# Softmax sums of self-attention: a full-tile reciprocal, or a trip by DMA through a 128x8 tile

## The chip, the cores and the metric

The kernel runs on one core of a Trainium2 chip. The metric is the device time of one execution, in microseconds (us), smaller being better. Before the change the median of three runs is 255.16 us (255.13 to 256.3).

## The reference

One post-norm decoder layer in float32 on x of shape (2, 256, 256):

```
x = layernorm(x + self_attention(x))       # latent q/k/v, half of q and k rotated, 16 heads of 16
x = layernorm(x + cross_attention(x, ctx)) # 16 heads, 512 context rows of 64
x = layernorm(x + moe(x))                  # 8 experts, top 2, and a shared expert
```

The change is in self-attention only:

```
scores = einsum("bhqd,bhkd->bhqk", q, k) / sqrt(16)
attn = softmax(scores)                     # exponentials divided by their sum over k
out = einsum("bhqk,bhkd->bhqd", attn, v)
```

The kernel divides after the product with v: it computes exp(scores) times [v, 1], which gives the undivided output rows and, as one row more, the sum of the exponentials, and multiplies the output by one over the sum.

## The kernel before, in words

Each engine has an instruction stream of its own, written out by hand, and streams wait for each other only by semaphores; an engine works strictly in its own order, so a wait holds back all that is behind it. DMAs from the SP queue are such a stream too.

Self-attention works on eight groups (NGRP): group i is batch i // 4 and four heads. One loop of nine iterations (`for i in range(NGRP + 1)`, four slots j = 0 to 3 each) is software-pipelined: in iteration i

- TensorE computes in slots 0 and 2 the scores of group i for their row maxima (L587), DVE reduces them to `mneg` (L1361, one reduction a slot) and splits the maximum into two parts (L1372 to L1376). The next scores wait for the reduction, since they use the same two banks of PSUM;
- TensorE turns the maxima of group i - 1 into rows (L599), DVE adds them to the queries `QS` (L1383);
- TensorE computes the transposed scores of group i - 2 (L613) and ScalarE their exponentials (L1100), in slots 0 and 2;
- in slot 2 TensorE multiplies the exponentials of group i - 3 with [v, 1] (L629), and ScalarE copies the result to `CT` (L1141). Head h of the group has partitions 32h to 32h + 15 for its output, and partition 32h + 16 holds its row of 256 sums;
- in slot 0 group i - 4 is normalised: TensorE multiplies CT with the 0/1 matrix `sel` (L639), which copies each head's row of sums to its 32 partitions, ScalarE copies that out of PSUM to `sums` (L1107), DVE takes the reciprocal of the 128x256 tile (L1332) and multiplies CT with it into `CN` (L1335).

Into the same loop are woven products of cross-attention's weights: steps E, G, M (L681, L694, L709) up to iteration 5, and U (L719) in iterations 6 to 8, copied out by ScalarE (L1127). In iteration 7, slots 2 and 3, the output projection of batch 0 (L647) uses CN of groups 0 to 3; DVE adds the residual (L1344) and takes the norm's statistics. In iteration 8 DVE applies the norm (L1354), TensorE transposes the result (L655), ScalarE copies it to x1T (L1145). Then cross-attention begins with its queries (L791). Groups 5, 6 and 7 are normalised in the first three turns of the cross-attention loop. SP has issued all its loads by 27 us and then waits until it stores the output (`y`, L331). GpSimd adds the output bias to x_nat (L393) and computes the norms' reciprocal roots.

Of the kernel before, what the change touches and what calls it, by code (L numbers as in the profile page):

```python
# [42 lines left out]
NGRP = 2 * NQUAD  # L43
ALAG = 2
PK = 776
LATE_STACKS = [(0, 3), (1, 0), (1, 1), (1, 2)]


# [20 lines left out]
def decoder_layer(nc, xT_in, pk_in, rope_in, spread_in, wE_in, wcT_in, wq_in, bv_up, xn_in, bo, wop_in, wu_in, sh_in,  # L69
                  kv_in, w13_in, w2_in, out):  # L70
    stack = ExitStack()
    with stack:
# [44 lines left out]
        bias_d = pk[:, 768:769]  # L117
        bias_u = pk[:, 769:773]
        one_rows = pk[:, 773:774]


        early = ExitStack()
# [7 lines left out]
        CN = sb("CN", [P, NQUAD, T], scope=early)  # L130
        sums = sb("sums", [P, SEQ], scope=early)
        rcp = sb("rcp", [P, SEQ], scope=early)
        sb("behind_dense", [P, 13 * T - 2 * NQUAD * T - 2 * SEQ], scope=early)
        V1 = sb("V1", [P, NT, NH, 32], scope=early)
        WoPT = sb("WoPT", [P, 4, D], scope=early)
        sel = sb("sel", [P, P], scope=early)
# [96 lines left out]
        pv_done = sem("pv_done")  # L233
        ct_sb = sem("ct_sb")
        sum_ps = sem("sum_ps")
        sums_sb = sem("sums_sb")
        rcp_sb = sem("rcp_sb")
        cn_sb = sem("cn_sb")
        E_ps = sem("E_ps")
        E_out = sem("E_out")  # L240
# [60 lines left out]
        @block.sync  # L301
        def _(sp):
            sp.dma_start(xT[:], xT_in).then_inc(ld_x, 16)
            sp.dma_start(pk[:], pk_in).then_inc(ld_pk, 16)
            sp.dma_start(spread_f[:], spread_in).then_inc(ld_spread, 16)
            sp.dma_start(rope[:], rope_in).then_inc(ld_rope, 16)

            def product_weights(g):
                pairs, hs = slice(2 * g, 2 * g + 2), slice(4 * g, 4 * g + 4)
                sp.dma_start(wE[:, pairs, :], wE_in[:, pairs, :]).then_inc(ld_wg[g], 16)  # L310
                sp.dma_start(wcT[:, hs], wcT_in[:, hs]).then_inc(ld_wg[g], 16)
                sp.dma_start(wq[:, hs, :], wq_in[:, hs, :]).then_inc(ld_wg[g], 16)

            product_weights(0)
            sp.dma_start(bv_row[:], bv_up.rearrange("(a n) -> a n", a=1).broadcast_to([P, D])).then_inc(ld_bv, 16)
            product_weights(1)
            product_weights(2)
            product_weights(3)
            sp.dma_start(x_nat[:], xn_in).then_inc(ld_xn, 16)
            sp.dma_start(bo_row[:], bo.rearrange("(a n) -> a n", a=1).broadcast_to([P, D])).then_inc(ld_bo, 16)  # L320
            sp.dma_start(WoPT[:], wop_in).then_inc(ld_wop, 16)
            sp.wait_ge(kv_rot, 10)
            for g in range(4):
                hs = slice(4 * g, 4 * g + 4)
                sp.dma_start(wu[:, hs, :], wu_in[:, hs, :]).then_inc(ld_wu[g], 16)
            sp.dma_start(sh[:], sh_in).then_inc(ld_sh, 16)

            out_rows = out.rearrange("b (u p) d -> p (b u) d", p=P)
            for t in range(NT):
                sp.wait_ge(norm_sb[2], t + 1)  # L330
                sp.dma_start(out_rows[:, t, :], y[:, t, :]).then_inc(stored, 16)  # L331
            sp.wait_ge(stored, 16 * NT)
# [3 lines left out]
        def _(pool):  # L336
# [36 lines left out]
            for b in range(2):  # L373
# [12 lines left out]
            g.affine_select(out=sel[:].rearrange("p (g r) -> p g r", g=4), in_=sel[:].rearrange("p (g r) -> p g r", g=4),  # L386
                            pattern=[[-32, 4], [0, 32]], compare_op=ALU.not_equal, fill=1.0,
                            base=-HD, channel_multiplier=1).then_inc(consts, 1)

            pool.wait_ge(ld_bo, 16)  # L390
            pool.wait_ge(ld_xn, 16)
# [110 lines left out]
        def _(pe):  # L502
# [115 lines left out]
            def attn_pv(i):  # L618

                b, g = i // NQUAD, i % NQUAD  # L620
                pe.wait_ge(exp_sb, 4 * i + 4)
                if i == 0:
                    pe.wait_ge(kvT_sb, 4)
                    pe.wait_ge(kvT_lo, 2)
                if i >= 1:
                    pe.wait_ge(sums_sb, i)
                for kc in range(2):
                    for hh in range(4):
                        mm = pe.matmul(ps[32 * hh:32 * hh + 32, 4, 0:SEQ], V1[:, 2 * b + kc, 4 * g + hh, :],  # L629
                                       probs[:, i % 2, hh, kc * SEQ:(kc + 1) * SEQ], start=(kc == 0), stop=(kc == 1),  # L630
                                       tile_position=(0, 32 * hh))
                mm.then_inc(pv_done, 1)

            def attn_sum(i):
                b, g = i // NQUAD, i % NQUAD
                if i == 0:
                    pe.wait_ge(consts, 7)
                pe.wait_ge(ct_sb, i + 1)
                pe.matmul(ps[:, 4, SEQ:2 * SEQ], sel[:], CT[:, g, b * SEQ:(b + 1) * SEQ], start=True, stop=True).then_inc(sum_ps, 1)  # L639

            def attn_proj(t, o, gs):

# [84 lines left out]
            for i in range(NGRP + 1):  # L727
                for j in range(4):
                    if i < NGRP and j % 2 == 0:
                        attn_max(i, j // 2)  # L730
                    if i >= ALAG and j % 2 == 0:
                        attn_exp(i - ALAG, j // 2)
                    if i >= 1 and j == 0:
                        attn_maxT(i - 1)
                    if (i, j) == (0, 2):
                        values(2)
                    if (i, j) in LATE_STACKS:
                        late_stack(LATE_STACKS.index((i, j)))
                    if i == 1:
                        if j == 0:  # L740
                            pe.wait_ge(v_sb, 2)
                        keep_busy(8 if j == 0 else 3, 4)
                    if i >= ALAG + 2 and j == 0:
                        attn_sum(i - ALAG - 2)
                    if i >= ALAG + 1 and j == 2:
                        attn_pv(i - ALAG - 1)
                    if i in (2, 3) and j == 1:
                        context_T(i - 2)
                    for step, p in PRODUCTS.get((i, j), []):
                        if step == "E":  # L750
                            step_E(p)
                        elif step == "M":
                            step_M(p)
                        else:
                            step_G(p)
                    if i == 6 and j == 1:
                        pe.wait_ge(E_out, NPAIR)
                        step_U(0, bank(5))
                    if i == 7 and j == 1:
                        pe.wait_ge(U_out, 1)  # L760
                        step_U(1, bank(5))
                    if i == 7 and j == 2:
                        pe.wait_ge(G_out, NPAIR)
                        attn_proj(0, ps[:, 6, 0:D], range(NQUAD))
                    if i == 7 and j == 3:
                        pe.wait_ge(U_out, 2)
                        attn_proj(1, ps[:, 5, 0:D], range(NQUAD))
                    if i == 8 and j < 2:
                        if j == 0:
                            pe.wait_ge(max_sb, 2 * NGRP)  # L770
                        step_U(2 + j, bank(j))
                    if i == 8 and j >= 2:
                        normed_T(0, x1, j - 2, 8 - j)

# [68 lines left out]
            def xpv(n, kc):  # L845
# [1 line left out]
                b = n // NPAIR  # L847
                pe.wait_ge(xexp_sb, NKC * n + kc + 1)
                if kc == 0 and n < 2:
                    pe.wait_ge(sums_sb, NGRP)  # L850
                if kc == 0 and n >= 2:
                    pe.wait_ge(ctxn_sb, n - 1)
                for hh in range(2):
# [209 lines left out]
        def _(act):  # L1063
# [38 lines left out]
            def attn_sums_out(i):  # L1102

                act.wait_ge(sum_ps, i + 1)
                if i >= 1:
                    act.wait_ge(rcp_sb, i)
                a.activation(sums[:], ps[:, 4, SEQ:2 * SEQ], ACT.Copy).then_inc(sums_sb, 1)  # L1107

            def step_E(p):
# [41 lines left out]
            for i in range(NGRP + 1):  # L1151
                for j in range(4):
# [5 lines left out]
                        stack_out(1, 5, slice(4, 6), 2)  # L1158
                    if i >= ALAG and j % 2 == 0:
                        attn_exp(i - ALAG, j // 2)  # L1160
                    if i >= ALAG + 2 and j == 0:
                        attn_sums_out(i - ALAG - 2)
                    if i >= ALAG + 1 and j == 2:
                        attn_ct(i - ALAG - 1)
# [107 lines left out]
        def _(dve):  # L1272
# [48 lines left out]
            def context_lo(b):  # L1321
                ks = slice(b * LK, (b + 1) * LK)
                dve.wait_ge(kvT_sb, 2 * b + 1)
                v.tensor_tensor(KA[DC:P, ks], ps[DC:P, 4, :], KA[DC:P, ks].bitcast(F32), ALU.subtract).then_inc(kvT_lo, 1)

            def attn_norm(i):

                b, g = i // NQUAD, i % NQUAD
                dve.wait_ge(sums_sb, i + 1)
                if i >= 1:  # L1330
                    dve.wait_ge(cn_sb, i)
                v.reciprocal(rcp[:], sums[:]).then_inc(rcp_sb, 1)  # L1332
                dve.wait_ge(rcp_sb, i + 1)
                c = slice(b * SEQ, (b + 1) * SEQ)
                v.tensor_tensor(CN[:, g, c], CT[:, g, c], rcp[:], ALU.mult).then_inc(cn_sb, 1)  # L1335

            def norm_stats(k, t, src, base):
# [47 lines left out]
            for i in range(NGRP + 1):  # L1385
                for j in range(4):
# [11 lines left out]
                        stack_out(1, 6, slice(6, 8))  # L1398
                    if i < NGRP and j == 2:
                        max_split(i)  # L1400
                    if i >= ALAG + 2 and j == 0:
                        attn_norm(i - ALAG - 2)
                    if i in (2, 3) and j == 1:
                        context_lo(i - 2)
                    if i == NGRP - 1 and j >= 2:
# [2 lines left out]
                        norm_stats(0, j - 2, ps[:, 8 - j, 0:D], x_nat)  # L1408
                    if i == NGRP and j >= 2:
                        norm_apply(0, j - 2, x1)  # L1410

            def query_lo(n):
                for hh in range(2):
# [74 lines left out]
            for n in range(NUNIT + LAG + 2):  # L1488
# [15 lines left out]
                if n < NUNIT:  # L1504
                    xmax(n, 2)
                if n < 3:
                    attn_norm(NGRP - 3 + n)
                if n < NUNIT:
                    xmax(n, 3)
                    xmax_split(n)  # L1510
# [149 lines left out]
```

## Time and profile before

| | |
|---|---|
| median of three runs | 255.16 us |
| the profiled execution's own time | 255.44 us |
| its span, first to last instruction | 253.7 us |
| mean granted TensorE clock over the span | 0.993 of full |
| busy, by engine | PE 238.6, DVE 194.2, ACT 120.6, POOL 119.8 us |
| iterations 4 to 8 of the self-attention loop | 45.5 to 76.6 us |

The profile is of one execution. Times are us from the start of the span unless marked ns. PE is TensorE's matmuls, PEld its weight loads, DVE VectorE, ACT ScalarE, POOL GpSimd, SP the queue that issues DMAs. L1332 is line 1332 of the kernel. Ends of matmuls are modelled: a group can start before the end that is given for the one ahead of it.

### The profile page before, as it was taken

The page shows a single profiled execution, that of the slowest core. Times are in us where ns is not written, and L with a number is a line of the kernel's source. Part 1 is how long each engine was busy: PE and PEld are TensorE (multiplying, and loading weights), DVE is VectorE, ACT ScalarE, POOL GpSimd, SP SyncE. Part 2 cuts the span into 40 slices and gives each one's busy share as a digit, 9 for nine tenths or more (in the row PEclk, how much of TensorE's full clock was granted, in tenths as well). Part 3 has the DMA queues.
Part 4 walks back from the last instruction along what each step waited for, and adds up shares of the span by engine and source line. Part 5 has one row for each costly group of instructions (what it writes and reads, how often), then busy time and mean ns, then how long its engine had stood idle before and what let it go on. Part 6 is the DMA issues. An engine that isn't in the chain of part 4 may idle for free.

```text
span 253.7 us, 4411 instructions
## 1 busy us (share of the span) xinstructions
PE 238.6 (94%) x1581; PEld 172.7 (68%) x1581; DVE 194.2 (77%) x348; ACT 120.6 (48%) x253; POOL 119.8 (47%) x170
## 2 busy tenths in 40 slices
PE   7989999978999999999899999999999999999991
PEld 4468797755656557675667776668776777778870
DVE  1377578799874899769889999995857895886685
ACT  2555358655566355454366554454344434513360
POOL 7297300000025528757666666784465646502353
PEclk9999999999999999999999999999999999999997
DMA  6999970000000660000000000000000000000002
GB/s 240 331 268 264 402 281 0 4 1 3 0 3 1 123 125 3 0 0 0 4 0 0 4 0 0 4 0 0 3 0 0 0 4 0 0 3 0 0 3 83
DMA packets 4501, 13.66 MB, mean 54 GB/s; under 512 B 513, under 2 KB 1281, under 8 KB 4353
## 3 DMA queue, kind: packets, MB, share of 16 engines
q1 hardware_dynamic: 4048, 11.29, 13.8%
q0 software_dynamic: 432, 2.10, 3.8%
q8 instruction: 13, 0.21, 0.4%
q14 instruction: 8, 0.06, 0.1%
HBM read 14.43 MB, written 0.52 MB: 59 GB/s over the span
## 4 chain that ended last, share of the span: by engine, by line
PE 70%; DVE 16%; DMA 5%; issue 2%; ACT 2%; SPq 2%; POOL 1%; POOLq 0%
PE ps L854 10%; PE ps L807 6%; PE ps L868 5%; PE ps L834 5%; PE ps L835 5%; PE ps L808 5%; DMA wq<-in_wq 5%; PE ps L791 5%; DVE rcp L1332 3%; PE ps L934 3%; PE ps L647 3%; DVE mneg L1361 3%; PE ps L841 2%; DVE xmneg L1423 2%; PE ps L709 2%
## 5 line engine op out<-in xcount | busy, mean ns | idle before, releaser
L1195 ACT ACTIVATE probs<-ps 128x512 f32<-128x512 f32 x64 | 38.0, 597 | 57.0 <-PE ps L835 56.0
L1423 DVE TENSOR_REDUCE xmneg<-ps 128x1 f32<-128x512 f32 x64 | 43.1, 688 | 18.0 <-PE ps L808 17.7
L454 POOL TENSOR_TENSOR psums<-psums,probs 128x512 f32<-128x512 f32 x32 | 41.2, 1287 | 11.2 <-ACT probs L1195 8.5
L450 POOL TENSOR_TENSOR psums<-probs 128x512 f32<-128x512 f32 x16 | 20.5, 1281 | 34.2 <-ACT probs L1195 22.6
L807 PE MATMUL ps<-KA,QA 128*128 128x512 f32 x64 | 30.1, 470 | 2.1 <-DVE xmneg L1423 2.1
L854 PE MATMUL ps<-probs,kv_dup 128*64 128x256 f32 x256 | 31.1, 385 | 0.0
L1441 DVE RECIPROCAL xrcp<-ps 128x256 f32<-128x256 f32 x16 | 28.0, 1751 | 1.1 <-PE ps L841 1.0
L1361 DVE TENSOR_REDUCE mneg<-ps 128x4 f32<-128x1024 f32 x16 | 19.6, 1224 | 9.5 <-PE ps L587 9.1
L834 PE MATMUL ps<-QA,KA 128*128 128x512 f32 x64 | 26.0, 406 | 0.0
L398 POOL TENSOR_TENSOR rstd<-mv,eps_col 128x1 f32<-128x1 f32 x12 | 2.3, 188 | 49.5 <-DVE mv L1349 49.2
L835 PE MATMUL ps<-QB,KB 68*128 68x512 f32 x64 | 25.4, 397 | 0.0
L808 PE MATMUL ps<-KB,QB 68*128 68x512 f32 x64 | 25.3, 395 | 0.0
L854 PEld LDWEIGHTS ps<-probs,kv_dup 128*64 128x64 f32 x256 | 17.0, 136 | 11.2 <-ACT probs L1195 3.0
L1100 ACT ACTIVATE probs<-ps 128x512 f32<-128x512 f32 x32 | 17.3, 593 | 10.6 <-PE ps L613 10.5
L807 PEld LDWEIGHTS ps<-KA,QA 128*128 128x128 f32 x64 | 12.0, 188 | 11.8 <-DVE xmneg L1423 5.8
L791 PE MATMUL ps<-x1T,M_sb 128*128 128x256 f32 x64 | 16.4, 380 | 0.5 <-ACT x1T L1145 0.5
L868 PE MATMUL ps<-U_sb,ctxn 128*128 128x256 f32 x64 | 16.5, 380 | 0.2 <-DVE ctxn L1446 0.2
L1187 ACT ACTIVATE QA<-ps 64x256 fp32r<-64x256 f32 x32 | 12.1, 378 | 8.8 <-PE ps L791 8.4
L1416 DVE TENSOR_TENSOR QB<-ps,QA 64x256 fp32r<-64x256 f32 x32 | 13.3, 416 | 3.7 <-ACT QA L1187 3.2
L1223 ACT ACTIVATE QB<-ps,own_rows 4x256 fp32r<-4x256 f32 x32 | 13.1, 455 | 4.9 <-PE ps L818 4.6
L834 PEld LDWEIGHTS ps<-QA,KA 128*128 128x128 f32 x64 | 12.1, 190 | 3.3 <-issue 0.8
L1332 DVE RECIPROCAL rcp<-sums 128x256 f32<-128x256 f32 x8 | 14.0, 1748 | 0.3 <-ACT sums L1107 0.2
(163 smaller groups left out, 464.1 us busy)
## 6 DMA issues: line engine op xcount, KB each, us to landing
wu<-in_wu SPq DMA_DIRECT2D x4, 640.0 KB, 9.8
wq<-in_wq SPq DMA_DIRECT2D x4, 512.0 KB, 13.9
wcT<-in_wcT SPq DMA_DIRECT2D x4, 384.0 KB, 12.6
wE<-in_wE SPq DMA_DIRECT2D x4, 320.0 KB, 11.5
w13T<-in_w POOLq DMA_DIRECT2D x1, 1024.0 KB, 7.8
x1T<-in_xT SPq DMA_DIRECT2D x1, 512.0 KB, 3.7
kvp<-in_kv POOLq DMA_DIRECT2D x1, 512.0 KB, 6.1
x_nat<-in_xn SPq DMA_DIRECT2D x1, 512.0 KB, 19.6
```

The lines of the kernel that those rows point to most:

```text
L454: g.tensor_tensor(psums[:, s, :], psums[:, s, :], probs[:, s, kc, :], ALU.add).then_inc(xadd_sb, 1)
L791: mm = pe.matmul(ps[:, query_bank(n), 0:SEQ], M_sb[:, c, p, :], x1T[:, c, b * SEQ:(b + 1) * SEQ], start=(c == 0), stop=(c == 1))
L807: pe.matmul(o, QA[:, s, hh, q], KA[:, b * LK:(b + 1) * LK], start=True, stop=False)
L808: pe.matmul(o, QB[:, s, hh, q], KB[:, b * LK:(b + 1) * LK], start=False, stop=True).then_inc(xmax_ps, 1)
L834: pe.matmul(o, KA[:, k0:k0 + P], QA[:, s, :, :], start=True, stop=False)
L835: pe.matmul(o, KB[:, k0:k0 + P], QB[:, s, :, :], start=False, stop=True).then_inc(xexp_ps, 1)
L854: mm = pe.matmul(ps[DC * hh:DC * hh + DC, 4 + n % 2, 0:SEQ], kv_dup[:, NKC * b + kc, 0, :], probs[:, n % 2, kc, hh * SEQ:(hh + 1) * SEQ], ...
L868: mm = pe.matmul(o, ctxn[:, p, t * P:(t + 1) * P], U_sb[:, p, :], start=(p == 0 and t < 2), stop=(p == NPAIR - 1))
L1195: a.activation(probs[:, n % 2, kc, :], ps[:, 2 + u % 2, :], ACT.Exp).then_inc(xexp_sb, 1)
L1361: v.tensor_reduce(mneg[:, i % 2, :, 2 * pr:2 * pr + 2].rearrange("p u h -> p h u"), ps[:, 0:2, :].rearrange("p h (u k) -> p h u k", u=2), ...
L1423: v.tensor_reduce(xmneg[:, n % 4, qt, hh:hh + 1], ps[:, u % 2, :], AX.X, ALU.max, negate=True).then_inc(xmax_sb, 1)
L1441: v.reciprocal(xrcp[:, n % 2, :], ps[:, 4 + n % 2, SEQ:2 * SEQ]).then_inc(xrcp_sb, 1)
```

## The change

For groups 0, 1, 2 and 4 (`TURNED`) the sums leave CT as four rows of 256 by one DMA, which spreads them over 128 partitions x 8; DVE takes the reciprocal of that 128x8 tile; a second DMA brings it back as four rows of 256 into the tile `rcp_rows`, whose other rows GpSimd has set to zero. TensorE's product with `sel`, now of `rcp_rows`, copies each row to its head's partitions in PSUM, and DVE multiplies CT with that directly. ScalarE's copy is gone for these groups. The four DMAs each way are on the SP queue. In the loop TensorE's product moves from slot 0 to the end of slot 3 of the same iteration, the reciprocal to slot 1 and the multiply to the end of slot 3. Groups 3, 5, 6 and 7 (`DIRECT`) go as before, in their old places. Waits are renumbered for the two kinds. The diff, its core:

```diff
@@ sync
+            def sums_to_cols(k):
+                i = TURNED[k]
+                b, g = i // NQUAD, i % NQUAD
+                sp.wait_ge(ct_sb, i + 1)
+                if k >= 2:
+                    sp.wait_ge(rcp_sb, k - 1)
+                sp.dma_start(sum_cols[:, k % 2, :], CT[HD:P:32, g, b * SEQ:(b + 1) * SEQ]).then_inc(cols_in[k % 2], 16)
+
+            def cols_to_rows(k):
+                sp.wait_ge(rcp_sb, k + 1)
+                if k == 0:
+                    sp.wait_ge(rows_zero, 1)
+                if k >= 2:
+                    sp.wait_ge(sum_ps, TURNED[k - 2] + 1)
+                sp.dma_start(rcp_rows[HD:P:32, k % 2, :], rcp_cols[:, k % 2, :]).then_inc(rows_in[k % 2], 16)
+
+            for k in range(len(TURNED)):
+                sums_to_cols(k)
+                cols_to_rows(k)
@@ gpsimd
+            pool.wait_ge(stack_ps, 6)
+            g.memset(rcp_rows[:], 0.0).then_inc(rows_zero, 1)
@@ tensor, attn_pv
-                    pe.wait_ge(sums_sb, i)
+                    pe.wait_ge(ct_sb, i)
+                if i - 1 in DIRECT:
+                    pe.wait_ge(sums_sb, DIRECT.index(i - 1) + 1)
+                elif i >= 2:
+                    pe.wait_ge(cn_sb, i - 1)
@@ tensor
+            def attn_rcp(i):
+
+                k = TURNED.index(i)
+                if k == 0:
+                    pe.wait_ge(consts, 7)
+                pe.wait_ge(rows_in[k % 2], 16 * (k // 2 + 1))
+                if i >= 1:
+                    pe.wait_ge(cn_sb, i)
+                pe.wait_ge(ct_sb, i + 2)
+                pe.matmul(ps[:, 4, SEQ:2 * SEQ], sel[:], rcp_rows[:, k % 2, :], start=True, stop=True).then_inc(sum_ps, 1)
...
-                    if i >= ALAG + 2 and j == 0:
+                    if i - ALAG - 2 in DIRECT and j == 0:
                         attn_sum(i - ALAG - 2)
...
+                    if i >= ALAG + 2 and j == 3 and i - ALAG - 2 in TURNED:
+                        attn_rcp(i - ALAG - 2)
@@ scalar
-                    if i >= ALAG + 2 and j == 0:
+                    if i - ALAG - 2 in DIRECT and j == 0:
                         attn_sums_out(i - ALAG - 2)
@@ vector
+            def attn_recip(i):
+
+                k = TURNED.index(i)
+                dve.wait_ge(cols_in[k % 2], 16 * (k // 2 + 1))
+                if k >= 2:
+                    dve.wait_ge(rows_in[k % 2], 16 * (k // 2))
+                v.reciprocal(rcp_cols[:, k % 2, :], sum_cols[:, k % 2, :]).then_inc(rcp_sb, 1)
+
             def attn_norm(i):
...
+                dve.wait_ge(sum_ps, i + 1)
+                v.tensor_tensor(CN[:, g, c], CT[:, g, c], ps[:, 4, SEQ:2 * SEQ], ALU.mult).then_inc(cn_sb, 1)
...
-                    if i >= ALAG + 2 and j == 0:
-                        attn_norm(i - ALAG - 2)
+                    if i >= ALAG + 2 and j == 1 and i - ALAG - 2 in TURNED:
+                        attn_recip(i - ALAG - 2)
+                    if i - ALAG - 2 in DIRECT and j == 0:
+                        attn_norm_direct(i - ALAG - 2)
...
+                    if i >= ALAG + 2 and j == 3 and i - ALAG - 2 in TURNED:
+                        attn_norm(i - ALAG - 2)
```

`attn_norm_direct` is the old `attn_norm` with its counts for the groups in `DIRECT`.

## Rows read from the trace of the kernel before

**Rows 1.** The page, part 1: busy us (share of the span) and instructions of each engine.
```profile
PE 238.6 (94%) x1581; PEld 172.7 (68%) x1581; DVE 194.2 (77%) x348; ACT 120.6 (48%) x253; POOL 119.8 (47%) x170
```

**Rows 2.** The page, part 2: busy tenths of the DMA engines, 40 slices of 6.34 us.
```profile
DMA  6999970000000660000000000000000000000002
```

**Rows 3.** Chain in order of time, 10 to 120 us: start, us, what.
```profile
47.84 1.67 DVE rcp L1332
...
59.19 1.67 DVE rcp L1332
```

**Rows 4.** Timeline of PE: start us, us, line, count, [idle before <- releaser].
```profile
49.91 1.06 PE L694 MATMUL ps<-resid,wcT 96*128 96x64 f32 x8
51.15 0.50 PE L587 MATMUL ps<-KS,QS 48*128 48x256 f32 x4 [0.18 <-DVE mneg L1361]
...
54.64 1.10 PE L709 MATMUL ps<-resid,wq 128*128 128x64 f32 x8
56.83 0.50 PE L587 MATMUL ps<-KS,QS 48*128 48x256 f32 x4 [1.08 <-DVE mneg L1361]
...
57.99 0.60 PE L639 MATMUL ps<-CT,sel 128*128 128x256 f32 x2
58.51 1.08 PE L719 MATMUL ps<-wu 128*64 128x256 f32 x8
...
62.50 0.50 PE L587 MATMUL ps<-KS,QS 48*128 48x256 f32 x4 [1.23 <-DVE mneg L1361]
...
67.09 3.69 PE L647 MATMUL ps<-WoPT,CN 128*128 128x256 f32 x16
...
71.64 0.60 PE L639 MATMUL ps<-CT,sel 128*128 128x256 f32 x2
72.17 1.95 PE L719 MATMUL ps<-wu 128*64 128x256 f32 x16
...
76.66 1.99 PE L791 MATMUL ps<-x1T,M_sb 128*128 128x256 f32 x8 [0.53 <-ACT x1T L1145]
```

**Rows 5.** Timeline of DVE, same columns.
```profile
47.75 1.74 DVE L1332 RECIPROCAL rcp<-sums 128x256 f32<-128x256 f32 x1
...
51.33 0.17 DVE L1375 COPY mpad<-mhi 128x8 f32<-128x8 f32 x1
...
53.43 1.74 DVE L1332 RECIPROCAL rcp<-sums 128x256 f32<-128x256 f32 x1
55.21 0.42 DVE L1335 TENSOR_TENSOR CN<-CT,rcp 128x256 f32<-128x256 f32 x1
...
69.16 0.42 DVE L1344 TENSOR_TENSOR resid<-ps,x_nat 128x256 f32<-128x256 f32 x1 [0.55 <-PE ps L647]
...
250.97 0.55 DVE L1354 TENSOR_SCALAR y<-ps,mv,rstd 128x256 f32<-128x256 f32 x1 [0.24 <-POOL rstd L400]
```

**Rows 6.** The instructions of tile y: ns min/median/max, first and last start.
```profile
L331 SPq DMA_DIRECT2D out<-y x4: 332/340/371, 248.3 to 251.5; - x4
...
DMA to landing us min/median/max: 1.7/1.7/1.8
```

**Rows 7.** DMA view of 251 to 253.7 us: packets, MB, share of 16 engines.
```profile
q1 hardware_dynamic: 288, 0.26, 28.3%
```

**Rows 8.** The page, part 6: DMA issues, size and us to landing.
```profile
x1T<-in_xT SPq DMA_DIRECT2D x1, 512.0 KB, 3.7
```

**Rows 9.** Timeline of ACT, columns as in rows 4.
```profile
43.66 0.38 ACT L1141 ACTIVATE CT<-ps 128x256 f32<-128x256 f32 x1
...
54.78 0.38 ACT L1141 ACTIVATE CT<-ps 128x256 f32<-128x256 f32 x1
...
61.34 0.38 ACT L1141 ACTIVATE CT<-ps 128x256 f32<-128x256 f32 x1
...
75.95 0.66 ACT L1145 ACTIVATE x1T<-ps 128x256 f32<-128x256 f32 x2
```

**Rows 10.** Timeline of POOL, same columns.
```profile
29.32 2.78 POOL L393 TENSOR_TENSOR x_nat<-x_nat,bo_row 128x256 f32<-128x256 f32 x4 [4.80 <-DMA bo_row<-in_bo]
```

More of the change, by code:

```diff
@@ L45 @@
 PK = 776
+TURNED = [0, 1, 2, 4]
+DIRECT = [3, 5, 6, 7]
 LATE_STACKS = [(0, 3), (1, 0), (1, 1), (1, 2)]
@@ L119, in decoder_layer @@
         one_rows = pk[:, 773:774]
+        sum_cols = sb("sum_cols", [P, 2, NE])
+        rcp_cols = sb("rcp_cols", [P, 2, NE])
         early = ExitStack()
@@ L132, in decoder_layer @@
         rcp = sb("rcp", [P, SEQ], scope=early)
-        sb("behind_dense", [P, 13 * T - 2 * NQUAD * T - 2 * SEQ], scope=early)
+        rcp_rows = sb("rcp_rows", [P, 2, SEQ], scope=early)
+        sb("behind_dense", [P, 13 * T - 2 * NQUAD * T - 4 * SEQ], scope=early)
         V1 = sb("V1", [P, NT, NH, 32], scope=early)
@@ L235, in decoder_layer @@
         sum_ps = sem("sum_ps")
+        rows_zero = sem("rows_zero")
         sums_sb = sem("sums_sb")
+        cols_in = [sem(f"cols_in{k}") for k in range(2)]
         rcp_sb = sem("rcp_sb")
+        direct_sb = sem("direct_sb")
+        rows_in = [sem(f"rows_in{k}") for k in range(2)]
         cn_sb = sem("cn_sb")
@@ L634, in attn_sum @@
             def attn_sum(i):
+                if i - 1 in DIRECT:
+                    pe.wait_ge(sums_sb, DIRECT.index(i - 1) + 1)
+                else:
+                    pe.wait_ge(cn_sb, i)
                 b, g = i // NQUAD, i % NQUAD
-                if i == 0:
-                    pe.wait_ge(consts, 7)
                 pe.wait_ge(ct_sb, i + 1)
                 pe.matmul(ps[:, 4, SEQ:2 * SEQ], sel[:], CT[:, g, b * SEQ:(b + 1) * SEQ], start=True, stop=True).then_inc(sum_ps, 1)
+            def attn_rcp(i):
[4 more added lines that the diff above has]
+                if i >= 1:
+                    pe.wait_ge(cn_sb, i)
+                pe.wait_ge(ct_sb, i + 2)
+                pe.matmul(ps[:, 4, SEQ:2 * SEQ], sel[:], rcp_rows[:, k % 2, :], start=True, stop=True).then_inc(sum_ps, 1)
             def attn_proj(t, o, gs):
@@ L849, in xpv @@
                 if kc == 0 and n < 2:
-                    pe.wait_ge(sums_sb, NGRP)
+                    pe.wait_ge(sums_sb, len(DIRECT))
                 if kc == 0 and n >= 2:
@@ L1104, in attn_sums_out @@
                 act.wait_ge(sum_ps, i + 1)
-                if i >= 1:
-                    act.wait_ge(rcp_sb, i)
+                if i != DIRECT[0]:
+                    act.wait_ge(direct_sb, DIRECT.index(i))
                 a.activation(sums[:], ps[:, 4, SEQ:2 * SEQ], ACT.Copy).then_inc(sums_sb, 1)
@@ L1324, in context_lo, with attn_norm_direct @@
                 v.tensor_tensor(KA[DC:P, ks], ps[DC:P, 4, :], KA[DC:P, ks].bitcast(F32), ALU.subtract).then_inc(kvT_lo, 1)
+            def attn_recip(i):
[4 more added lines that the diff above has]
+                v.reciprocal(rcp_cols[:, k % 2, :], sum_cols[:, k % 2, :]).then_inc(rcp_sb, 1)
             def attn_norm(i):
                 b, g = i // NQUAD, i % NQUAD
[L1329 to L1333, printed above, removed]
-                c = slice(b * SEQ, (b + 1) * SEQ)
+                c = slice(b * SEQ, (b + 1) * SEQ)
+                dve.wait_ge(sum_ps, i + 1)
+                v.tensor_tensor(CN[:, g, c], CT[:, g, c], ps[:, 4, SEQ:2 * SEQ], ALU.mult).then_inc(cn_sb, 1)
+            def attn_norm_direct(i):
+                b, g = i // NQUAD, i % NQUAD
+                c = slice(b * SEQ, (b + 1) * SEQ)
+                k = DIRECT.index(i)
+                dve.wait_ge(sums_sb, k + 1)
+                if k >= 1:
+                    dve.wait_ge(cn_sb, DIRECT[k - 1] + 1)
+                v.reciprocal(rcp[:], sums[:]).then_inc(direct_sb, 1)
+                dve.wait_ge(direct_sb, k + 1)
                 v.tensor_tensor(CN[:, g, c], CT[:, g, c], rcp[:], ALU.mult).then_inc(cn_sb, 1)
@@ L1506, in _ @@
                 if n < 3:
-                    attn_norm(NGRP - 3 + n)
+                    attn_norm_direct(NGRP - 3 + n)
                 if n < NUNIT:
```

## The prediction

> **What bounds the kernel now.** I read the busy shares first. TensorE (PE) is busy 94% of the span and VectorE (DVE) 77% [rows 1]; such shares average over stages, so the place of the change has to be read in order of time. The DMA line of the 40 slices comes next: from the seventh slice on (38 us) the DMA engines are idle but for the two slices from 82 to 95 us [rows 2], so the new transfers, all between 44 and 72 us, meet no traffic. Then the chain of waits in order of time. The reciprocal of groups 0, 1 and 2 stands on it with 1.67 us each (three such pieces) [rows 3]. Last the timelines of DVE, PE and ScalarE (ACT) over self-attention. I call "iteration i" the i-th turn of the self-attention loop; group i is normalised in iteration i + 4. Iterations 4, 5, 6 and 7 begin on PE with the L587 matmuls. Iterations 5, 6 and 7 start at 51.15, 56.83 and 62.50 us, so the period is 5.68 and then 5.67 us. PE idled 0.18, 1.08 and 1.23 us just before these starts, waiting for the second maximum of the iteration on DVE [rows 4], which stands behind the reciprocal. So DVE sets the period there, but PE lies close behind: what can be gained is PE's idle time, not DVE's saved time.
>
> **What the change removes.** Groups 0, 1, 2 and 4 lose a 1.74 us reciprocal each [rows 5]; in its place comes one on 128x8. The nearest row is a 128x8 copy, 0.17 us [rows 5]. Scaled by size the old one gives 1.74 x 8/256 = 0.05, so 0.05 to 0.2 covers it; I take 0.18. The multiply now reads PSUM: the 128x256 add with a PSUM operand takes 0.42 us, as does the multiply today [rows 5]: no cost. DVE thus sheds about 1.56 us per turned group, 6.2 us in all. ACT sheds four copies of the sums; it only matters in iteration 8 (below). The sel matmul stays one per group but moves from j = 0 to j = 3, now with a new wait for a DMA. It takes 0.52 us of PE (57.99 to 58.51) [rows 4].
>
> **What the change adds: the latency L of a DMA.** The path is ct_sb, SP, DMA, 128x8 reciprocal, SP, DMA, matmul. No small SBUF-to-SBUF transfer is in the trace. The nearest row is a store of y, 128 pieces of 1 KB from the same SP queue: 1.7 us from issue to landing (1.8 at most) [rows 6]; the last one's issue begins at 251.5, where DVE ends its tile (250.97 + 0.55) [rows 5, 6]. In the last 2.7 us, with two stores, 288 packets took 28.3% of 16 engines x 2.7 us = 12.2 us [rows 7]; without the 32 tiny ones that is about 0.048 us a packet, or 0.38 us for the eight of one engine. So about 1.3 us of the 1.7 is latency whatever the size. From below, pieces of 32 B that cost nothing: L = 1.3. From above, the 3.7 us of the 512 KB x1T load [rows 8]. I take 1.72, the row it is nearest to.
>
> First leg: CT of group 0 ends at 44.04 (43.66 + 0.38) [rows 9], its reciprocal could start at 47.75 [rows 5]: 3.7 us of cover. For group 2, CT ends 4.0 us after the start of iteration 5 (54.78 + 0.38 - 51.15) [rows 9], and the reciprocal comes 2.28 us after that of iteration 6 (53.43 - 51.15): 3.2 us of cover with the new period of 4.96. So the first leg is free up to L = 3.2; beyond that DVE stalls at the reciprocal and the second maximum behind it, and PE's next L587, go late. SP holds nothing else until the stores of y.
>
> Second leg: the reciprocal starts 2.28 us into an iteration, ends at 2.46, and the rows land at 2.46 + L = 4.18. The queue behind PE's wait is L587 of the next iteration, for which DVE's first maximum waits; whatever this wait costs, all lose.
>
> **The sum, by iterations.**
> - Iteration 4: PE has only 0.18 us idle. L694 starts at 49.91 and lasts 1.06, less 0.07 of overlap with the next group: 50.90. The rows would be there at 47.93 + 1.72 = 49.65. The moved matmul ends at 51.42 and L587 starts then rather than at 51.15: 0.27 lost. The slot that it leaves at j = 0 gives nothing back, since L587 at j = 2 waits for the first maximum.
> - Iteration 5: L709 starts at 54.64 and takes 0.94 without a wait behind it (1.10 by the row less 0.16 of overlap): it ends 4.43 into the iteration; the rows are there at 4.18. The matmul ends at 4.95. Against 5.68: 0.73 gained.
> - Iteration 6: 0.52 of the sel matmul goes from in front of L719 [rows 4]. The new matmul also waits for CT of group 3, ending at 61.72 now (61.34 + 0.38), 4.89 into the iteration; that moves up by 0.52 to 4.37 [rows 9]. With 0.05 for the wait the matmul runs from 4.42 to 4.94; against 5.67: 0.73 gained.
> - Iteration 7: group 3 is normalised directly, as now; the projection still starts when CN is done, 4.59 after the start (67.09 - 62.50) [rows 4]: 0.
> - Iteration 8: the sel matmul at 71.64 goes from in front of L719 at 72.17 [rows 4]; U, the last exponentials, CT and the two x1T copies (75.95, 0.66 us) [rows 9] follow 0.52 earlier, and the query at 76.66 waits for them. The matmul of group 4 comes back behind the transposes, in the 0.53 us which PE idled before the query. It is just covered: 0.52 gained.
>
> Sum: 0.27 lost and 0.73 + 0.73 + 0.52 gained = 1.71 us. What is late next is PE itself in iterations 4 and 5, ACT in 6 and 8. The last group of direct reciprocals, all of cross-attention and the experts come behind it and only shift. GpSimd's new memset waits for the sixth stack and pushes the bias adds, now at 29.32 to 32.1 us, by some 3 us; DVE needs them at 69.16 [rows 5, 10]: nothing.
>
> The profiled execution took 255.44 us, of which 253.7 are span and 1.7 lie around it; it gives 253.7 after. The median of the runs shown is 255.16, 0.3 lower, and from it I forecast 253.5 us.
>
> **A rule of the skill against a row.** The store row says 1.7 us for L [rows 6]. The Trainium skill, DMA: Bandwidth & Descriptors, section "Anatomy of one DMA", gives about 2.0 us of fixed cost for GpSimd's path, most of it the receipt of the write. By that the second leg would end 0.03 to 0.06 late in iterations 5 and 6 and the gain would be about 1.6 us: the row decides and nothing changes.
>
> **The rivals.**
> 1. *The pieces are dear.* One side of each transfer has only four rows. If the four rows set how it is shared out, four engines carry 32 pieces each, and at the 0.048 us of a 1 KB piece this takes 1.54 us in place of 0.38: L = 2.86. Each of iterations 5 and 6 then gains 5.68 - 2.98 - L = -0.16 (2.98 is 2.46 for the rows' start plus 0.52 of matmul), iteration 4 stays at 0.27 lost, iteration 8 gives 0.52: in all -0.07, so 255.2 us. L between 2.0 and 2.86 gives 5.65 - 2L. For it: no row shows a transfer with so few rows. Against: a 32 B piece moves a 32nd of the bytes. By the Trainium skill, same page, section "Why a DMA increments its semaphore by 16 and not by 1", the number of engines is the largest up to 16 that divides the slowest dimension of both sides, here four; it speaks for the sharing, not for the price of a piece, and no trace here shows it.
> 2. *The round trip replaces the reciprocal, slower than before.* Place: PE's wait before the moved matmul, in every turned iteration. It decides from L = 2.82, where 5.65 - 2L is zero. Above 2.95 iteration 4 loses too, and iteration 8 above some 2.85, so the sum is 11.45 - 4L. At the upper bound of 3.7 us that is -3.35: 258.5 us. For: the 3.7 us row. Against: that load carries 512 KB, ours 4 KB.
> 3. *More than PE's order allows on paper.* If iteration 4 hides the matmul (PE's modelled ends are late by 0.2 to 0.3) the gain is 2.0 to 2.2: 253.1 us.
> 4. *It does not do what it says*: the waits in front of PE's matmuls, now several each, and the lost prefetch of weights cost 0.1 to 0.2 us in each of eight places, of which half is on the path. Gain 1.0: 254.2 us.
>
> **How the numbers follow.** Forecast, gain 1.3 to 2.0 (253.1 to 253.9): 0.48. Rival 3: 0.10. Rival 4, gain 0.7 to 1.3: 0.18. Rival 1, gain -0.5 to 0.7: 0.16. Rival 2, beyond that: 0.08. The bound for faster or slower is 0.5%, 1.28 us: faster 0.48 + 0.10 and 0.02 of rival 4 = 0.60; slower 0.06; same 0.34. The range, 252.9 to 255.4, holds the first three and most of rival 1.
>
> **What would show it.** In the trace after: starts of L587 about 4.95 us apart from iteration 5 on, with no idle before the moved matmul in iterations 4 and 5 (if it waits for rcp_rows there, L is over 1.97); L587 of iteration 5 later than now by 0.3; DVE idle between the split and the multiply; landing of rcp_rows and sum_cols at 1.5 to 2.0 us; the query 1.7 us earlier, and that difference kept to the end. Wrong if PE's wait for the rows is the largest new row, or if the gain up to the query is lost again in cross-attention.

## The result: 0.5% faster, as forecast in kind, three quarters of the forecast in size

| | before | after |
|---|---|---|
| median of the runs | 255.46 us | 254.27 us |
| lowest run | 255.13 us | 253.71 us |
| span of the profiled execution | 253.7 us | 252.3 us |
| ratio after to before, 95% interval | | 0.9951, [0.9937, 0.9965] |

The medians are over all 20 runs of each kernel; the ratio leaves out the few that took over 1.5% longer than the fastest. The ratio is a gain of 1.25 us (0.9 to 1.6), the profile shows 1.4; forecast were 1.7 us and 253.5 us. The measured time lies in the range. But 1.25 us is 0.49%, a hair short of the 0.5% from which the prediction speaks of "faster" (chance 0.60; "same" had 0.34), and it falls into the interval of rival 4 (gain 0.7 to 1.3, chance 0.18), not into that of the forecast (1.3 to 2.0).

The page of the changed kernel, part 1 (busy us and share; compare rows 1):

```profile
PE 239.6 (95%) x1581; PEld 173.0 (69%) x1581; DVE 188.9 (75%) x348; ACT 119.4 (47%) x249; POOL 120.5 (48%) x171
```

DVE lost 5.3 us of work, ACT 1.2; the kernel gained 1.4. (Between the start of iteration 4 and the query, DVE's busy time fell from 27.35 to 20.73 us, of which the four reciprocals are 6.2 as forecast; ahead of iteration 4 this profile has 0.9 us more of it than the one before.) How the gain arises is read from PE's timeline over the iterations (columns as in rows 4; line numbers have moved: L587 is now L619, L613 L645, L599 L631, L629 L665, L639 for the turned groups L689, L694 L744, L709 L759, L719 L769, L791 L843):

```profile
45.39 0.50 PE L619 MATMUL ps<-KS,QS 48*128 48x256 f32 x4
...
47.21 0.51 PE L619 MATMUL ps<-KS,QS 48*128 48x256 f32 x4 [0.49 <-DVE mneg L1429]
...
49.83 1.06 PE L744 MATMUL ps<-resid,wcT 96*128 96x64 f32 x8
50.72 0.65 PE L689 MATMUL ps<-rcp_rows,sel 128*128 128x256 f32 x2
51.30 0.50 PE L619 MATMUL ps<-KS,QS 48*128 48x256 f32 x4
...
53.13 0.50 PE L619 MATMUL ps<-KS,QS 48*128 48x256 f32 x4 [0.50 <-DVE mneg L1429]
...
54.80 1.10 PE L759 MATMUL ps<-resid,wq 128*128 128x64 f32 x8
55.74 0.65 PE L689 MATMUL ps<-rcp_rows,sel 128*128 128x256 f32 x2
56.32 0.50 PE L619 MATMUL ps<-KS,QS 48*128 48x256 f32 x4
...
56.99 0.66 PE L631 MATMUL ps<-ident,mpad 128*128 128x128 f32 x4
57.57 1.08 PE L769 MATMUL ps<-wu 128*64 128x256 f32 x8
...
60.92 0.67 PE L689 MATMUL ps<-rcp_rows,sel 128*128 128x256 f32 x2 [0.59 <-ACT CT L1193]
61.52 0.51 PE L619 MATMUL ps<-KS,QS 48*128 48x256 f32 x4
...
69.73 0.51 PE L645 MATMUL ps<-QS,KS 50*128 50x256 f32 x4
...
75.25 1.99 PE L843 MATMUL ps<-x1T,M_sb 128*128 128x256 f32 x8
```

"The query" is the first matmul of cross-attention, L843 here. Take the starts of the iterations (45.39, 51.30, 56.32, 61.52, 69.73 and the query at 75.25) and of the kernel before (45.47, then [rows 4]; iteration 8 at 70.71): the differences are the durations in the first two columns of this table. The third is the prediction's, the rest belong to experiments below. Iterations that an edit doesn't touch agree within 0.02 us from profile to profile (iteration 7 lasts 8.21 in all seven), so differences of a few hundredths can be read.

| iteration, us | before | after | forecast | e1 | e4 | e5 | e6 | e7 |
|---|---|---|---|---|---|---|---|---|
| 4 | 5.68 | 5.91 | 5.95 | 5.42 | 5.42 | 5.44 | 5.43 | 5.68 |
| 5 | 5.68 | 5.02 | 4.95 | 4.53 | 5.38 | 5.03 | 4.53 | 5.02 |
| 6 | 5.67 | 5.20 | 4.94 | 4.54 | 5.20 | 5.20 | 5.01 | 5.20 |
| 7 | 8.21 | 8.21 | 8.21 | 8.21 | 8.21 | 8.21 | 8.21 | 8.21 |
| 8, to the query | 5.95 | 5.52 | 5.43 | 5.95 | 5.52 | 5.52 | 5.52 | 5.52 |
| sum | 31.19 | 29.86 | 29.48 | 28.65 | 29.73 | 29.40 | 28.70 | 29.63 |

PE's idle time ahead of iterations 5, 6 and 7 (0.18, 1.08 and 1.23 us) [rows 4] is gone from there. In its place stand 0.50 us for the first maximum in iterations 4 and 5 (the slot that the sel matmul left), and 0.59 us for CT in iteration 6. Iterations 4 to 6, where DVE was relieved, gained 0.90 us together; the 0.43 of iteration 8 has another source: its sel matmul now stands where PE was idle before the query, as the prediction had it. From the query to the end of the span it is 177.0 us before and 177.0 after: nothing was given back in cross-attention. (The rest of the 1.4 is 0.08 us by which iteration 4 starts earlier.)

DVE's side of iteration 5 (start us, us, idle before):

```profile
51.85 1.23 DVE L1429 TENSOR_REDUCE mneg<-ps 128x4 f32<-128x1024 f32 x1
52.99 0.68 DVE L1451 TENSOR_TENSOR QS<-ps,QS 128x512 fp32r<-128x512 f32 x1
53.59 0.19 DVE L1384 RECIPROCAL rcp_cols<-sum_cols 128x8 f32<-128x8 f32 x1
53.70 1.20 DVE L1429 TENSOR_REDUCE mneg<-ps 128x4 f32<-128x1024 f32 x1
...
56.43 0.42 DVE L1391 TENSOR_TENSOR CN<-CT,ps 128x256 f32<-128x256 f32 x1 [1.04 <-PE ps L689]
```

The 128x8 reciprocal takes 0.19 us (forecast 0.18), the multiply with its PSUM operand 0.42 as forecast, and DVE idles 1.04 us for PE where it used to be full [rows 5]. It no longer holds up PE's next iteration; PE still waits 0.50 us within iterations 4 and 5 for DVE's first maximum.

The trip itself, in the DMA view of the window in which group 0's sums go out (40 slices of 0.075 us; the copy is issued at 44.00):

```profile
DMA  0000000000000000000222000000000000040000
...
DMA packets 133, 0.01 MB, mean 4 GB/s; under 512 B 132, under 2 KB 132, under 8 KB 132
...
q1 hardware_dynamic: 132, 0.00, 2.0%
```

The pieces move in slices 19 to 21 (the first is 0), 1.3 to 1.6 us after the issue; what is before is latency. There are 132 packets on the queue, 128 pieces and four more. The stores of y had 16 more for 128 (288 for two) [rows 7]. So four engines took part, each with one packet more; the busy share of 2 tenths in slices 19 to 21 fits four of 16. By the Trainium skill, DMA: Bandwidth & Descriptors, section "Why a DMA increments its semaphore by 16 and not by 1", the number is the largest up to 16 that divides 4 and 128. The trace agrees. The price that rival 1 put on it did not come: 2.0% of 16 engines x 3 us is 0.96 us, or 7 ns a packet in place of 48, so 32 pieces cost an engine some 0.25 us. (The return leg of group 2, 58.7 to 61.7 us, has 2.4% for 132 packets, 9 ns each.)

### The profile page after: what moved, and what is told of

It is laid out like the page before. It is cut to its first block, busy times and chain, and to the rows that moved or that the text cites. A ratio compares the mean times of both kernels' runs of the same rounds, so it can differ in the third digit from the quotient of the medians.

```text
span 252.3 us, 4422 instructions
## 1 busy us (share of the span) xinstructions
PE 239.6 (95%) x1581; PEld 173.0 (69%) x1581; DVE 188.9 (75%) x348; ACT 119.4 (47%) x249; POOL 120.5 (48%) x171
## 4 chain that ended last, share of the span: by engine, by line
PE 81%; DVE 12%; ACT 2%; issue 2%; POOL 1%; POOLq 0%
PE ps L906 10%; PE ps L859 6%; PE ps L920 5%; PE ps L886 5%; PE ps L887 5%; PE ps L860 5%; PE ps L843 4%; PE ps L759 3%; PE ps L986 3%; PE ps L540 3%; PE ps L697 3%; PE ps L744 3%; PE ps L619 3%; PE ps L893 2%; DVE xmneg L1495 2%; PE ps L665 2%
## 5 line engine op out<-in xcount | busy, mean ns | idle before, releaser
L843 PE MATMUL ps<-x1T,M_sb 128*128 128x256 f32 x64 | 16.4, 380 | 0.0
L1269 ACT ACTIVATE sil<-ps 128x256 f32<-128x256 f32 x18 | 6.9, 384 | 15.0 <-PE ps L986 14.3
```

The source lines that it names most:

```text
L843: mm = pe.matmul(ps[:, query_bank(n), 0:SEQ], M_sb[:, c, p, :], x1T[:, c, b * SEQ:(b + 1) * SEQ], start=(c == 0), stop=(c == 1))
```

## The experiments

Each kernel is compared with runs of the kernel before on the same chip. The place of the query relative to the start of iteration 4 tells more than the medians, since most gains here are smaller than the spread of the times.

**e1: DVE's relief without any move.** The question: how much was there to be had?

```diff
 (kernel before)
+                if i in [0, 1, 2, 4]:
+                    v.tensor_tensor(CN[:, g, c], CT[:, g, c], sums[:], ALU.mult).then_inc(cn_sb, 1)
+                    return
                 v.reciprocal(rcp[:], sums[:]).then_inc(rcp_sb, 1)
...
-                    act.wait_ge(rcp_sb, i)
+                    act.wait_ge(cn_sb, i)
```

> The kernel before with the reciprocals of groups 0, 1, 2 and 4 left out and nothing else moved: CT is multiplied by the sums, so the division of these groups is missing. Theory A (DVE's reciprocal set the period, and the new place of the sel matmul gives part of the relief back): iterations 4, 5 and 6 shrink by PE's idle time of the kernel before, 0.18 + 1.08 + 1.23 = 2.5 us, iteration 8 by nothing; span 251.2, a gain of 2.5 us against 1.4 in the changed kernel. Theory B (DVE's relief brings only what the changed kernel gained, the placement costs nothing): gain 1.0 to 1.5 us, span 252.2 to 252.7.

Measured: 252.84 us, ratio 0.9877 [0.983, 0.9924], span 251.2. Iterations 4 to 6 gave 0.26, 1.15 and 1.13 us, iterations 7 and 8 nothing: theory A, and B is out. The reciprocals were worth 2.5 us, so the changed kernel gains 1.2 us less than they alone would give. Over iterations 4 to 6 it is 0.90 against 2.54; 0.43 comes back in iteration 8, which e1 leaves as it was.

**e2: the changed kernel without the trip.** Is it the DMAs that cost them?

```diff
 (changed kernel)
-            for k in range(len(TURNED)):
-                sums_to_cols(k)
-                cols_to_rows(k)
...
-                pe.wait_ge(rows_in[k % 2], 16 * (k // 2 + 1))
+                pe.wait_ge(rows_zero, 1)
...
-                    if i >= ALAG + 2 and j == 1 and i - ALAG - 2 in TURNED:
-                        attn_recip(i - ALAG - 2)
```

> The changed kernel without its eight DMAs and 128x8 reciprocals: the moved matmuls read the rows that GpSimd set to zero, so the output of groups 0, 1, 2 and 4 is zero. Everything else is in its place. Theory A (the trip is wholly hidden): span 252.3 as with the trip, within 0.1 us; the matmul of iteration 6 still waits for CT, iterations 4, 5 and 6 stay at 5.9, 5.0 and 5.2 us. Theory C (the wait for the rows is what made iteration 6 longer than forecast, or the small DMAs disturb other work): 0.2 us or more faster, iteration 6 at 4.95.

Measured: 254.41 us, ratio 0.9942 [0.9921, 0.9962], span 252.6. Its PE timeline is the changed kernel's: the query comes 29.86 us after the start of iteration 4 in both, and iteration 6 still waits. The row of that wait:

```profile
60.87 0.67 PE L685 MATMUL ps<-rcp_rows,sel 128*128 128x256 f32 x2 [0.59 <-ACT CT L1189]
```

Theory A; C is out, the trip costs nothing where it stands, though the span is not within 0.1 us of 252.3 as A had it. (In the changed kernel the weight load of this matmul is listed as waiting 1.05 us for the DMA; with no DMA the matmul starts at the same place, so that label misleads.) The 0.3 us more of its span arises behind the query, 177.4 us to the end; why is not shown.

**e3: two hops in the second leg.** Would PE feel a longer trip, and how long is one?

```diff
 (changed kernel)
-                sp.dma_start(rcp_rows[HD:P:32, k % 2, :], rcp_cols[:, k % 2, :]).then_inc(rows_in[k % 2], 16)
+                sp.dma_start(mid_cols[:, k % 2, :], rcp_cols[:, k % 2, :]).then_inc(mid_in[k % 2], 16)
+                sp.wait_ge(mid_in[k % 2], 16 * (k // 2 + 1))
+                sp.dma_start(rcp_rows[HD:P:32, k % 2, :], mid_cols[:, k % 2, :]).then_inc(rows_in[k % 2], 16)
```

> The changed kernel with the second leg made of two DMAs one behind the other (through another 128x8 tile); results unchanged. Theory A with a latency of about 1.8 us a hop: rows arrive 3.6 to 3.7 us after the reciprocal, at 6.1 into the iteration; iterations 4, 5 and 6 become about 6.7 us each (now 5.9, 5.0, 5.2) and the query of iteration 8 comes 0.6 us later: 4.5 to 4.8 us slower than the changed kernel, span 257, slower than the kernel before by 3. If a hop is only 1.3 us: 1 to 1.5 us slower than the changed kernel. Theory D (PE would be idle anyway, the wait is not on the path): within 0.5 us of the changed kernel.

Measured: 263.85 us, ratio 1.0312 [1.025, 1.0374], span 261.4. D is out: the wait is on the path. Iterations 4 and 5 last 6.66 and 6.62 us, as the 1.8 us a hop had it, but the whole is 9 us slower than the changed kernel, not 4.8: iteration 6 lasts 8.51 us (6.7 expected), iteration 7 9.78 (8.21) and iteration 8 7.19 (6.1). SP's timeline (start, us to issue) over iterations 5 and 6:

```profile
54.76 0.51 SPq L353 DMA_DIRECT2D mid_cols<-rcp_cols  x1
56.46 0.54 SPq L355 DMA_DIRECT2D rcp_rows<-mid_cols  x1
...
61.38 0.51 SPq L353 DMA_DIRECT2D mid_cols<-rcp_cols  x1
64.44 0.54 SPq L355 DMA_DIRECT2D rcp_rows<-mid_cols  x1
```

PE's timeline, its longest wait:

```profile
66.23 1.22 PE L693 MATMUL ps<-rcp_rows,sel 128*128 128x256 f32 x2 [3.35 <-DMA rcp_rows<-mid_cols]
```

Two stretches of 2 us by engine (busy us of PE, PEld, DVE, ACT, POOL, then the granted clock, DMA share, GB/s):

```profile
54.00:56.00 2.00, 1.92 (x16) 1.24 (x20) 1.90 (x4) 0.86 (x3) 0.00 (x0) 0.55 0.02 1
...
68.00:70.00 2.00, 2.00 (x12) 1.55 (x10) 1.54 (x2) 1.08 (x2) 0.00 (x0) 0.50 0.00 0
```

Each second hop is issued when the first has landed: 1.70 us in iteration 5, but 3.06 in iteration 6 and 2.9 in iteration 8. That is 2.6 us of the excess.

And the granted clock, seen in slices of half a microsecond, was 0.50 (the 1.2 GHz level) from 54.5 to 57.5 us (the 0.55 is a mean with the part before), after PE had idled 0.50, 0.57 and 0.50 us in the 7 us ahead, and again from 64.5 to 71, from within the 3.35 us wait on. Iteration 7, which has no trip of its own on the path, took 9.78 us in place of 8.21; in iteration 5 the low clock cost nothing to be seen, since PE waited for the rows anyway. A long wait of PE can thus cost twice. All four runs of this kernel have a lower mean clock (0.967 to 0.976) than the 23 runs of the kernel before beside them (0.980 to 0.995), so the loss is not that of one execution. But idle time alone doesn't tell when the clock falls: the kernel before idled 1.08 and 1.23 us and had 1.00 from 44 to 78 us, and e3 itself has 1.00 behind its wait of 1.66 us in iteration 8.

Rival 2 of the prediction is real as a mechanism; its formula, 11.45 - 4L, gave a loss of 3.0 us for L = 3.6 and the kernel lost 7.7, since it knew neither the clock nor the long hops.

**e4: group 0's matmul in the next idle slot.** Can the 0.50 us for the first maximum take it up?

```diff
 (changed kernel, tensor; likewise attn_norm(0) on vector, ahead of max_rows)
+                    if (i, j) == (ALAG + 3, 0):
+                        attn_rcp(0)
...
-                    if i >= ALAG + 2 and j == 3 and i - ALAG - 2 in TURNED:
+                    if i > ALAG + 2 and j == 3 and i - ALAG - 2 in TURNED:
```

> The changed kernel with the sel matmul and the multiply of group 0 moved on by one slot, from the end of iteration 4 to slot 0 of iteration 5, behind the maxima's transposes, where PE idles 0.50 us for DVE's first maximum. Theory A (PE's order sets the period): iteration 4 falls from 5.9 to 5.33 and iteration 5 stays within 0.1 of 5.02: 0.5 us faster than the changed kernel, span 251.8. Theory E (the matmul costs PE the same wherever it stands, or DVE's multiply in front of the added maxima takes it back): iteration 5 grows by 0.4 to 0.6, span 252.3.

Measured: 254.2 us, ratio 0.9944 [0.992, 0.9969], span 252.5: no gain over the changed kernel. The time looked like theory E, and the profile shows what took the gain back. Iteration 4 fell to 5.42 (A had 5.33): taking the matmul out gives back 0.49 us, not 0.58, since the group in front of it, L744, takes 0.99 to the start of L619 (44.40 to 45.39 in the changed kernel) and 0.89 to that of L689 (49.83 to 50.72). Iteration 5 grew to 5.38. Group 1's reciprocal in DVE's timeline:

```profile
53.74 0.19 DVE L1386 RECIPROCAL rcp_cols<-sum_cols 128x8 f32<-128x8 f32 x1
```

And in PE's timeline the end of that iteration:

```profile
54.50 1.10 PE L759 MATMUL ps<-resid,wq 128*128 128x64 f32 x8
55.75 0.70 PE L689 MATMUL ps<-rcp_rows,sel 128*128 128x256 f32 x2
```

PE was ready at 54.50 + 0.94 = 55.44 and started at 55.75. The multiply of group 0, now ahead of the reciprocal, had put it later within the iteration (2.74 us in place of 2.29), and 55.75 is 1.82 us behind its end at 53.93. That is the latency L, measured on the path, if it was the rows that PE waited for; e5 tests it. Theory E's second half was near: the multiply takes the gain back, but by way of the trip. It shows how little room the changed kernel had: its rows were due at 53.78 + 1.82 = 55.60, PE asked for them at 55.74.

**e5: the same with the reciprocal earlier.** If L is what e4 hit, moving the reciprocal must free it.

```diff
 (e4, vector)
                         attn_max(i, j // 2)
+                    if i >= ALAG + 2 and j == 0 and i - ALAG - 2 in TURNED:
+                        attn_recip(i - ALAG - 2)
...
-                    if i >= ALAG + 2 and j == 1 and i - ALAG - 2 in TURNED:
-                        attn_recip(i - ALAG - 2)
```

> e4_next_slot with DVE's 128x8 reciprocals moved forward, directly behind the iteration's first maximum and ahead of the added maxima. In e4_next_slot PE waited 0.3 us in iteration 5 for rows whose reciprocal had been pushed back by the multiply of group 0. Theory A (the wait is the trip's latency, 1.82 us behind the reciprocal's end): the rows land near 3.8 us into the iteration, PE is ready at 4.44, iteration 5 falls from 5.38 to 5.0; the query comes 29.4 us after the start of iteration 4 (29.86 in the changed kernel, 29.73 in e4_next_slot). Theory E (the matmul costs PE the same wherever it stands): iteration 5 stays at 5.4.

Measured: 253.6 us, ratio 0.9933 [0.9908, 0.9959], span 251.8. Iteration 5 is 5.03, the query 29.40 us after the start of iteration 4, as A had it. E is out: the matmul in slot 0 costs iteration 5 nothing, with group 0's multiply still in front of the added maxima.

**e6: the remaining two placements.** Group 1's matmul to slot 0 of iteration 6, group 2's into another bank of PSUM.

```diff
 (e5, tensor; likewise the multiplies on vector)
-                    if (i, j) == (ALAG + 3, 0):
-                        attn_rcp(0)
+                    if i in (ALAG + 3, ALAG + 4) and j == 0:
+                        attn_rcp(i - ALAG - 3)
...
+                if i == 2:
+                    pe.wait_ge(G_out, NPAIR)
+                    pe.matmul(ps[:, 6, 0:SEQ], sel[:], rcp_rows[:, k % 2, :], start=True, stop=True).then_inc(sum_ps, 1)
+                    return
```

> e5_early_recip, and group 1's sel matmul and multiply moved to slot 0 of iteration 6 as well, and group 2's matmul put into PSUM bank 6, so that it no longer waits for ScalarE's copy of CT out of bank 4. Theory A (PE's order, the 0.6 us per inserted matmul and the wait for CT are the missing part of the relief): iterations 4, 5 and 6 last 5.4, 4.5 and 5.1 us (changed kernel 5.9, 5.0, 5.2), the query comes 28.7 us after the start of iteration 4, 1.1 us sooner than in the changed kernel; span 251.2, a ratio of 0.990 to 0.991 to the kernel before. Theory F (something else holds iteration 6, such as the first leg landing late in the shorter period): iteration 6 stays at 5.2 or more and the gain over the changed kernel is at most 0.6 us.

Measured: 252.7 us, ratio 0.989 [0.987, 0.991], span 250.9; the query after 28.70 us as forecast. In PE's timeline L693 is group 1's matmul in its new slot and L688 that of group 2. The wait for CT is gone:

```profile
56.23 0.60 PE L693 MATMUL ps<-rcp_rows,sel 128*128 128x256 f32 x2
56.76 1.08 PE L773 MATMUL ps<-wu 128*64 128x256 f32 x8
...
58.45 1.07 PE L665 MATMUL ps<-probs,V 128*32 128x256 f32 x16
59.45 0.70 PE L688 MATMUL ps<-rcp_rows,sel 128*128 128x256 f32 x2
60.08 0.50 PE L619 MATMUL ps<-KS,QS 48*128 48x256 f32 x4
```

It beats both kernels, by 2.8 us the one before and by about 1.5 the changed one, and does the whole computation. Of the 1.4 us between its span and the changed kernel's, 0.28 lie ahead of iteration 4 (which starts at 45.11 in place of 45.39), where the edit does nothing; the edit's own part is 1.16, to the query. F is out.

**e7: group 0 not turned.** Was iteration 4 really a loss?

```diff
 (changed kernel)
-TURNED = [0, 1, 2, 4]
-DIRECT = [3, 5, 6, 7]
+TURNED = [1, 2, 4]
+DIRECT = [0, 3, 5, 6, 7]
```

> The changed kernel with only groups 1, 2 and 4 turned; group 0 goes as in the kernel before. Theory A: iteration 4 lasts 5.68 as before in place of 5.91, 5 and 6 stay at 5.0 and 5.2: 0.2 us faster than the changed kernel, so turning group 0 was a loss. Theory G (what iteration 4 loses comes back in iteration 5, since the maxima and rows are ready earlier): no difference in the query's place, 29.86 us after the start of iteration 4.

Measured: 253.97 us, ratio 0.994 [0.9921, 0.9959], span 252.1, the query after 29.63 us: 0.23 us sooner with one group fewer turned. The interval of the times doesn't tell it from the changed kernel; the timeline does. A; G is out.

## Why the prediction was right, and where the 0.4 us went

- *What bounds.* That PE's idle time, not DVE's saved time, is the gain, held: 6.2 us less of reciprocals brought 0.90 us in iterations 4 to 6. e1 gave the whole of PE's idle time there, 2.5 us.
- *The size.* By the times, 1.25 us, the gain lies below the forecast's own interval; by the profile, 1.41 us (1.33 between the start of iteration 4 and the query), just inside it. The mechanism was right; the sizes of the terms below were not.
- *Iteration 4, a loss of 0.27.* Measured 0.23; e7 shows it by taking the group out. That it is so near is in part luck: the matmul started 0.10 us earlier than reckoned (5.33 into the iteration, not 5.43) and lasted 0.06 longer.
- *The latency L.* Taken as 1.72 from the stores of y [rows 6]; measured 1.82 in e4, 1.70 a hop in e3. The trip is hidden in all four groups (e2), in iteration 5 with 0.14 us to spare; the prediction had 0.25. The Trainium skill, DMA: Bandwidth & Descriptors, section "Anatomy of one DMA", gives about 2.0 us of fixed cost for GpSimd's path. On SP's queue 1.82 was measured here, so the row was the better guide.
- *The mis-sized term: the sel matmul, 0.52 us at every place.* At its new place, in front of L619, it takes 0.58 to 0.60 from its start to the next group's. At its old place in front of the U product it gives back only 0.44: from the start of L631 to that of L769 it is 0.58 now (56.99 to 57.57), and with L639 between them it was 1.02 from L599 to L719 (57.49 to 58.51). So iteration 5 gained 0.66 for 0.73, iteration 8 0.43 for 0.52, and iteration 6 lost 0.08 twice. In front of the U product the same matmul takes 0.53 in e6 (56.23 to 56.76), so it is the place that counts; with the wait for the DMA left out (e2) nothing changes. Why the place in front of L619 costs more is not shown.
- *Iteration 6, 0.47 in place of 0.73.* The two 0.08 and a third thing: CT ended at 60.77, but the matmul began at 60.92, 0.15 behind it (in e2, e4, e5 and e7 too), where I had put 0.05 for a wait. e6 takes the wait for CT away: from L665 to the sel matmul are 1.00 us (58.45 to 59.45) in place of 1.67 (59.25 to 60.92). Iteration 5 lost 0.07, iteration 6 0.26, iteration 8 0.09, and iteration 4 won 0.04: the missing 0.38 us of 1.71.
- *Rivals.* 1: the sharing over four engines is there, the price is not. 2: not at L = 1.8, but e3 shows the mechanism. 3: no, iteration 4 hid nothing. 4: the extra cost at PE's matmuls exists, at 0.06 to 0.1 us a place, and by the times the gain of 1.25 us is in its interval. The causes that it named, waits and weights loaded late, are not shown.

## What to carry to other kernels

When an engine that sets the period is relieved, the gain ends at the idle time of the next one, and work moved at the same time must go into that next engine's remaining gaps; here the same relief was worth 0.90 us over iterations 4 to 6 with the matmul at their end, and 2.06 in e6, where two of the three matmuls stand in slot 0 and the third no longer waits for CT (with iteration 8 it is 1.33 and 2.49). For such a matmul, read its price from a row at the place it goes to, not at the place it leaves. A trip by DMA of 1.8 us each way can stand in a 5 us loop if both legs are placed by their latency; check the slack (0.14 us here) before anything around it is shortened. A rearrangement that brings nothing may have exposed the next wait: look for it in the timeline before dropping it.

## What the runs showed of the hardware

- A 4 KB copy between two places of SBUF from SP's queue took 1.70 us from the start of its issue to the issue of the DMA that waited for it (e3, 128 to 128 partitions), and 1.78 to 1.85 us to the start of the matmul that waited for it (e3 and e4, 128 partitions to 4 rows; 1.82 from the end of the reciprocal in e4). Its pieces of 32 B took 7 to 9 ns each.
- In e3, two of four such hops over 128 rows took 2.9 and 3.06 us. In both windows a 16 KB packet of the instruction queue ran just before the pieces. The first of them (61.3 to 64.7 us, slices of 0.085 us):

```profile
GB/s 0 0 0 0 0 0 0 0 0 0 0 0 193 0 16 24 6 0 0 0 0 0 0 1 2 0 0 0 0 0 0 0 0 0 0 0 0 0 0 0
...
q8 instruction: 1, 0.02, 1.7%
...
mid_cols<-rcp_cols SPq DMA_DIRECT2D x1, 4.0 KB, 3.0
```

  Most pieces move at 62.5 to 62.7 and a few not until 63.3. That the instruction fetch held them up is a guess from two cases, and no run here tries it. In the changed kernel such a packet ran at 72.7 us, just before the pieces of group 4's return leg, and these were over by 73.2; that transfer ran over four engines.
- In e3 PE's granted clock was at 0.50 twice, from 54.5 to 57.5 us behind three idle stretches of 0.50 to 0.57 us, and from 64.5 to 71 during and behind one of 3.35 us. It stayed at 1.00 behind idle stretches of 1.08 and 1.23 us in the kernel before, and of 0.49, 0.50 and 0.59 us in the changed kernel, whose mean over the span is 0.992. What decides between them is not shown.
